# Attention kernel: diagonal tiles turned by eight transposes of 64 rows in two groups, in place of 64 unit products in strips

### What does this kernel compute?

```python
N_HEADS, SEG = 16, 64
scores = einsum('bnhd,bmhd->bhnm', q, k) / sqrt(Dh)          # Dh = 16
terrace_allowed = causal & ((dblk == 0) | (dblk == 1))       # same block of 64, or the one before
att_t = softmax(where(terrace_allowed, scores, -inf))
out_t = einsum('bhnm,bmhd->bhnd', att_t, v)                  # the local part
att = softmax(where(causal, scores, -inf))
pcs = (att * exp(index_decays)).sum over the 64 rows of a block
...                                                          # decayed sums of k v from pcs: out_lin
y = tw * out_t + (1.0 - tw) * out_lin
```

### What was edited?

A quad's turning is done by `nc.tensor.transpose` on 64 rows of Tt with all 128 columns of the output's partitions, one for each tile and each half (e), in place of one product for each tile, half and strip of 32 columns. The four of the first half now stand ahead of the next quad's first scores, the four of the second half behind them. The semaphore `s_TT` counts two steps a quad, and the second half waits for the first.

```diff
             def keep_transposed(g):
-                dve.wait_ge(s_TT, g + 1)
+                dve.wait_ge(s_TT, 2 * g + 2)
...
-            def turned(g):
+            def turned(g, e):
                 q = g % NQ
-                pe.wait_ge(s_E, unit(g, 0) + 1)
-                if g:
-                    pe.wait_ge(s_Y, g)
-                if g >= NQ and q == 2:
-                    pe.wait_ge(s_pTs, g // NQ)
-                if g >= NQ and q == 3:
-                    pe.wait_ge(s_kvr, g // NQ)
-                if g >= 2 * NQ and q == 0:
-                    pe.wait_ge(s_kvn, g // NQ - 1)
+                if e:
+                    pe.wait_ge(s_TT, 2 * g + 1)
+                else:
+                    pe.wait_ge(s_E, unit(g, 0) + 1)
+                    if g:
+                        pe.wait_ge(s_Y, g)
+                    if g >= NQ and q == 2:
+                        pe.wait_ge(s_pTs, g // NQ)
+                    if g >= NQ and q == 3:
+                        pe.wait_ge(s_kvr, g // NQ)
+                    if g >= 2 * NQ and q == 0:
+                        pe.wait_ge(s_kvn, g // NQ - 1)
+                half = slice(e * SEG, (e + 1) * SEG)
                 for s in range(NQ):
-                    for e in range(2):
-                        for x in STRIPS:
-                            ins = nc.tensor.matmul(M[x, s * P + e * SEG:s * P + (e + 1) * SEG],
-                                                   Tt[:, q, s, e * SEG + x.start:e * SEG + x.stop],
-                                                   ident[:, e * SEG:(e + 1) * SEG], start=True, stop=True)
+                    ins = nc.tensor.transpose(M[:, s * P + e * SEG:s * P + (e + 1) * SEG],
+                                              Tt[half, q, s, e * SEG:e * SEG + P], ident[half, half])
                 ins.then_inc(s_TT, 1)
...
                 sums_of(g - 2, 3, (1,))
+                turned(g, 0)
                 next_scores(g, 1)
-                turned(g)
+                turned(g, 1)
                 next_scores(g, 2)
```

### What did one profiled run look like?

The page is one execution under the profiler, slowest core; times in us unless marked ns, Lnnn a source line. Parts: engine busy times, 40 slices in busy tenths (PEclk is TensorE's granted clock), DMA queues, the critical chain, the costliest instruction groups (busy, mean ns, idle before and its releaser), DMA issues. The chain is left out here.

```text
span 2521.0 us, 107266 instructions
## 1 busy us (share of the span) xinstructions
PE 2123.9 (84%) x43952; PEld 1629.8 (65%) x43952; DVE 1816.8 (72%) x4507; ACT 1546.2 (61%) x3824; POOL 1521.3 (60%) x3168
## 2 busy tenths in 40 slices
PE   8789999999999999988499443899999997876893
PEld 5557777777767777765378342677767765654782
DVE  6689999989989998846355552677777775764456
ACT  5578889988888988824233221566766664653330
POOL 3367778877878887885545365454445444356452
PEclk9989999999999999998799655899999998888896
DMA  6911111111121111134466443111111110733456
GB/s 214 281 53 43 47 48 47 43 50 43 46 76 50 43 43 50 24 127 164 114 216 208 165 159 118 31 52 50 54 49 51 43 35 30 250 147 115 143 149 227
DMA packets 188837, 245.65 MB, mean 97 GB/s; under 512 B 41673, under 2 KB 144982, under 8 KB 187457
## 3 DMA queue, kind: packets, MB, share of 16 engines
q1 hardware_dynamic: 161824, 182.08, 24.1%
q0 software_dynamic: 19872, 50.41, 5.9%
q10 hardware_dynamic: 6656, 6.31, 0.9%
HBM read 136.08 MB, written 106.50 MB: 96 GB/s over the span
## 5 line engine op out<-in xcount | busy, mean ns | idle before, releaser
L672 ACT ACTIVATE at_E<-at_S,at_mn 128x1024 f32<-128x1024 f32 (+7 forms) x704 | 592.1, 847 | 58.9 <-DVE at_mn L741 45.6
L741 DVE TENSOR_REDUCE at_mn<-at_S 128x1 f32<-128x1024 f32 (+3 forms) x448 | 484.5, 1100 | 6.2 <-PE at_S L851 5.8
L892 PE MATMUL at_pcs<-at_E,at_c 128*32 128x256 f32 (+1 forms) x4864 | 410.6, 339 | 2.5 <-issue 2.4
L851 PE MATMUL at_S<-am_sk,am_sq 96*32 96x512 bf16 (+3 forms) x4608 | 375.3, 348 | 9.3 <-ACT at_E L672 2.3
L609 POOL TENSOR_TENSOR at_kvo<-am_kh,am_vh 128x256 f32<-128x256 f32 x512 | 304.8, 629 | 0.1
L892 PEld LDWEIGHTS at_pcs<-at_E,at_c 128*32 128x32 f32 x4864 | 227.1, 109 | 27.1 <-issue 5.4
L1363 POOL DMA_INDIRECT expert_out<-m_ysb,m_dst x158 | 155.4, 984 | 133.7 <-issue 75.2
L594 POOL TENSOR_TENSOR at_half<-at_half 128x128 f32<-128x128 f32 (+4 forms) x640 | 185.5, 290 | 50.1
L662 ACT ACTIVATE at_Tt<-at_S,at_mn 128x192 f32<-128x192 f32 x512 | 174.1, 431 | 59.9 <-DVE at_mn L729 59.8
L851 PEld LDWEIGHTS at_S<-am_sk,am_sq 96*32 96x32 bf16 x4608 | 146.6, 97 | 81.1 <-ACT at_E L672 31.7
L892 PE MATMUL at_pcs<-at_Tt,at_c 128*32 128x128 f32 x1024 | 177.9, 275 | 0.9 <-issue 0.9
(11 more groups left out here) (393 smaller groups left out, 5711.6 us busy)
## 6 DMA issues: line engine op xcount, KB each, us to landing
m_xg<-expert_rows SPq DMA_DIRECT2D x158, 129.0 KB
am_sq<-q_parts SPq DMA_DIRECT2D x192, 64.0 KB, 2.4
am_sk<-k_parts SPq DMA_DIRECT2D x192, 64.0 KB, 2.3
memory_rows<-m_blank SPq DMA_DIRECT2D x16, 516.0 KB
gl_hx<-memory_rows SPq DMA_DIRECT2D x32, 258.0 KB, 4.5
m_wgu<-in_f_wgu SPq DMA_DIRECT2D x2, 4096.0 KB
rt_yin<-expert_out SPq DMA_DIRECT2D x7, 1024.0 KB, 12.3
fn_yin<-expert_out SPq DMA_DIRECT2D x7, 1024.0 KB, 8.1
```

What stands on the lines that cost most here:

```text
L672: ins = nc.scalar.activation(E[:, at:at + w], S[v % NS_B][:, i * CW:i * CW + w], ACT.Exp, bias=mn[:, q, s, 1 + j:2 + j], scale=-1.0, accum ...
L741: nc.vector.tensor_reduce(mn[:, q, :, :].rearrange("p s k -> p (s k)")[:, at[0]:at[0] + 1], S[v % NS_B][:, 0:w], AX.X, ALU.min).then_inc(s ...
L851: ins = nc.tensor.matmul(S[v % NS_B][x, at:at + cw], sq[:, u, t * P + x.start:t * P + x.stop], sk[:, u, c0 + c:c0 + c + cw], start=True, s ...
L892: ins = nc.tensor.matmul(pcs[j * R:(j + 1) * R, cols[0]:cols[1]].rearrange("p (b c) -> p b c", c=P), lhsT, rhs, start=(n, j) not in touche ...
```

### How fast was the old version?

| | |
|---|---|
| time, median of 3 runs | 2501.88 us (2498.71 to 2502.81) |
| the profiled execution: time, span | 2522.7 us, 2521.0 us |
| busy in the span | PE 2123.9 us (84%), PEld 1629.8 (65%), DVE 1816.8 (72%), ACT 1546.2 (61%), POOL 1521.3 (60%) |
| busy in the 300 us from 400 to 700 us (attention) | PE 289.18, PEld 219.76, DVE 278.22, ACT 267.49, POOL 243.06 |
| granted clock of the tensor engine there | 1.00 |
| unit products that turn (line 869), whole span | 8192, of 221 ns each, 150.9 us busy |

### Faster or slower?

Slower: a run takes 1.0% more time than it did.

| | before | after |
|---|---|---|
| time, median | 2500.88 us (2498.71 to 2502.81, 4 runs) | 2528.0 us (2521.65 to 2530.92, 4 runs) |
| the profiled execution: time, span | 2522.7 us, 2521.0 us | 2530.92 us, 2529.2 us |
| ratio after to before | | 1.0105, 95% interval 1.0082 to 1.0128 |
| instructions in the trace | 107266 | 92930 |

The kernel became 27 us slower. Forecast were 2497 us and a range up to 2515 us, so the time lies outside it and on the other side.

A forecast was written before the change was run, and what follows sets the result against it. Tensor and vector engines, both nearly full and waiting for each other in turn, were taken to bound the attention stage. 13 us less 5 gave about 8, cut to 5 for shape changes: 2497 us, range 2476 to 2515 us.

The forecast's parts named there:

- Late scores cost 0.3 us in one quad of four, 10 us, of which half is made up: Attention stage: the first half's wait and transposes delay the next scores, 32 x 0.3 = 10 us, half made up later.
- Eight transposes save 0.2 us of the tensor engine in a quad, 13 us where it counts: Attention stage: eight transposes, 0.92 us, replace weight loads of 1.12 us; a gain in two quads of four, 13 us.
- The other side: a drain of 0.1 us at each change of shape, 2515 us: Attention stage: four strip/full-column changes a quad add 0.4 us, ending near 2515 us; chance of slower by over 0.2%: 0.29.
- The tensor engine waits for the vector engine ahead of the key-value products, so gains before it are lost: Attention stage, third quad of a head: a 0.89 us wait for vector engine outputs loses what is won before it.

### Why was the prediction wrong?

The main cause of the measured 27 us is where the first group of four transposes stands: ahead of the next quad's first scores. In two of the four quads of a head it waits for the scalar engine to copy the one PSUM bank that all turned results share, and the scores, which need no such copy, wait behind it, as the tensor engine takes its products in the program's order. The vector engine then has nothing to reduce for 0.82 us in the third quad and 0.35 us in the fourth. An undisturbed head grows from 28.60 to 29.98 us, 43 us over 31 heads; stalls of the kernel before that went away took 19 us of that back. With both groups put behind the scores and nothing else changed, the kernel took 2487.19 us in place of 2528.0 us; with the old 64 products in strips put back but split around the scores in the same way it took 2547.9 us, against 2502.2 us for the kernel before in the same comparison.

Point by point:

- *Late scores cost 0.3 us in one quad of four, 10 us, of which half is made up.* This is the step that failed: 5 us in the sum, 43 us in the traces. The mechanism was right, but it was looked for in the fourth quad only, where it cost 0.45 us and not 0.3 us. The third quad stood at nothing in the sum. It has the same wait, for the copy of the head's turned sums, and there it costs 0.92 us: 0.54 us of wait and 0.38 us for the group. With both groups behind the scores in the third quad alone the kernel took 2497.79 us, 30 us less; with the fourth as well 2483.8 us, 14 us less again, as the 0.45 us of that interval times 31 says. The function `turned` has three waits that hold in one quad each; two of them, in the third and fourth quad, are for such copies of the scalar engine. One was checked against the timeline, the other was not. Nor was half of it made up: the other two intervals of a head stayed at 6.71 and 6.77 us. The vector engine is busy there nearly without a gap and can't catch up.
- *Eight transposes save 0.2 us of the tensor engine in a quad, 13 us where it counts.* The loads are cheaper than estimated, four in 0.32 us against 0.45 us. But with both groups behind the scores the loader stands still in the fourth quad for 0.37 us ahead of the first group and 0.20 us between them, the latter for the semaphore between the groups, and the whole takes 1.28 us from one run of scores to the next, against 1.05 us before. So nothing is saved on the engine there, and an undisturbed head is 28.60 us with products and with transposes.
- *What the transposes really gave* was not in the sum: the irregular stalls went away, 0.63 us a head or 19 us. With both groups behind the scores this is the whole gain, and the kernel is 0.6% faster than before.
- *The other side: a drain of 0.1 us at each change of shape, 2515 us.* The time did end on the other side, but not by this. No run shows the 0.1 us. The one hold-up seen at a change from strips to transposes is longer, 0.37 us, yet hidden: the kernel with both groups behind the scores has it, and its undisturbed head is as long as before.
- *The tensor engine waits for the vector engine ahead of the key-value products, so gains before it are lost.* This fits the traces: the idle time of 1.43 us at the mark that follows is the same before and after.

The stalls of before are gaps inside a run of loads, which no semaphore ends. Two of them (timeline of PEld, kernel before):

```profile
723.41 0.14 PEld L851 LDWEIGHTS at_S<-am_sk,am_sq 96*32 96x32 bf16 x3
724.44 0.11 PEld L851 LDWEIGHTS at_S<-am_sk,am_sq 96*32 96x32 bf16 x5 [0.90 <-issue]
...
762.48 0.14 PEld L892 LDWEIGHTS at_pcs<-at_Tt,at_c 128*32 128x32 f32 x2
763.34 0.16 PEld L892 LDWEIGHTS at_pcs<-at_E,at_c 128*32 128x32 f32 x8 [0.72 <-issue]
```

The eight loads of one unit of scores are split into three and five with 0.90 us between them. Ahead of the scores, the values' products and the weighted sums (lines 851, 885 and 892) the kernel before has 25 such gaps from 400 to 1000 us, 13.9 us together, which is about 0.63 us a head; the kernel with both groups of transposes behind the scores has none there. The kernel before, the one with its loads left out and the one with the products split have these stalls, with 106666 or 107266 instructions; the four with 92930 have almost none (heads of 28.85 us or more occur twice with both groups behind).

The traces point to instruction blocks. The instruction queue q8 moves one block for about 250 instructions of the tensor engine, and its packets can be set beside the gaps. From 160 to 1000 us the kernel before has 35 gaps at these three lines. They last 0.16 to 2.72 us, but 30 of them end 1.20 to 1.57 us after the last packet landed, and so do all 33 of the kernel with the loads left out. Of all weight loads of the same stretch only 7% begin that long after a packet. The gap that ends at 724.44 follows a packet that began at 721.61 and took 1.29 us. So what ends a stall is, most likely, the arrival of instructions. No run changed the fetch alone, and why some blocks come late stays open: the next heads' loads, the main other traffic, are not the reason (left out, the heads stayed uneven and the time was 2503.27 us), and whether it is the number of instructions or the dense bursts of the 64 products no run separates. With the bursts halved, in the kernel with the products split, 0.36 us a head were left.

### What carries over to other kernels?

On an engine that takes its work in the program's order, before moving work ahead of something else, list every wait that moves with it, quad by quad or stage by stage, and read from the timeline when each is met; what needs no wait should go first. Where the neighbour is busy with hardly a gap, time lost in one interval is not made up in the next. To see small causes apart, take the period between two marks of the same instruction in undisturbed rounds, and keep its mean apart from its least.

### What did the runs show of the hardware?

- A change from strips of 32 columns to tiles of 64 rows and 128 columns holds the weight loader up. In the fourth quad of the kernel with both groups behind the scores the first group's loads begin 0.37 us after the last load of the strips, just as the scores' products end (647.86), though the copy that it waits for had ended 0.58 us before (647.21 against 647.79). In the kernel before, loads of strips follow those of the scores at the same place without a gap. The Trainium skill, "TensorEngine Tiling (Array Packing)", section Key Properties, says that a change of tiling mode drains the engine; this trace agrees in that direction. Back from the transposes to the strips, the loads follow within 0.07 us (648.62 to 648.69).
- Loads of 64x128 f32 follow each other by 0.06 us: four take 0.32 us where one lasts 0.14 us. Loads of 128x128 f32 in the expert stage take about 0.115 us a step (eight in 0.94 us), though one of them lasts 0.14 us as well. No run tells whether the rows or the columns moved behind each load make the difference.
- Gaps inside a run of instructions, with no semaphore behind them, go with the 19 us of stalls in the kernel before and went away with 13% fewer instructions. In the trace of before 30 of 35 end 1.20 to 1.57 us after a packet of the instruction queue landed. The Trainium skill, "Runtime: NRT & Kernel Launch", section Instruction fetch mechanics, says that instructions are streamed in blocks of 16 KiB and that the cost at a block's edge is mostly hidden. The page of before shows 353 packets and 5.78 MB on the instruction queue, 16 KB each; if these gaps are that cost, it was not hidden here; the times of the packets speak for it, but no run changed the fetch alone.
